# A decoder layer on one core: the first block's x in two parts, projection weights by halves of the heads, and more of the first block's jobs placed in the stream

## What was changed

The first block's x is loaded and split in two parts of 128 features, each followed by a piece of wv. The pieces of wv, wq and wk are half as wide (512 columns, eight heads): the pieces of the first eight heads come first, then the features' matrix, then the pieces of the other eight. The high part of the first x is now ScalarE's. The second half of the first block's values, the splits of the second half's pieces, and the context products become jobs with times of their own. The keys' constant blocks are made in four parts, by GpSimd as jobs of the stream in place of one pass ahead of it. VectorE clears two banks in place of eight, ahead of its clearing of the cross attention's values. All times of the schedule, of `HOLD` and of `LATER` have new numbers.

```diff
@@ -96,28 +97,29 @@
 
 
 
-ATT = dict(project=(-2.397, -1.539), turn_keys=(2.004, 2.284), q_features=0.91, k_features=0.944,
-           attend=(1.761, 3.758), state=(2.697, 3.71), output=(3.718, 4.667), turn_output=5.579, values_0=2.035,
-           values_1=0.095)
...
-MISC = dict(keys=6.832, tail=8.292, setup=0.909, setup_d=1.015, load_x=1.404, split_x=-3.754, load_stream=11.123,
-            experts_0=-7.69, experts_1=-5.301, rows_in=-1.611, up=1.751, down=4.284)
+ATT = dict(project=(-2.33, -1.562), turn_keys=(2.048, 2.108), q_features=0.938, k_features=0.953,
+           attend=(1.746, 3.725), state=(2.68, 3.713), output=(3.722, 4.674), turn_output=5.522, values_0=1.13,
+           values_1=1.242)
...
+MISC = dict(values=3.155, values_d=0.244, split=0.282, split_d=0.376, context=1.713, keys=2.827, tail=10.896,
+            setup=2.472, setup_d=0.969, load_x=-1.721, split_x=-3.376, load_stream=15.291, experts_0=-7.656,
+            experts_1=-5.12, rows_in=-5.137, up=1.841, down=4.096)
 
 
...
@@ -128,11 +130,16 @@
         jobs.append((when, len(jobs), (kind, b, n)))
 
 
-    for n in (*range(0, 2 * NT, 2), *range(1, 2 * NT, 2)):
+    for n in range(0, 2 * NT, 2):
         put(-9, "values", 0, n)
     put(-9, "project", 0, 0)
     put(-9, "project", 0, 1)
-    put(-9, "context", 0, 0)
+    for c in range(NT):
+        put(MISC["values"] + c * MISC["values_d"], "values", 0, 2 * c + 1)
+
+    for i in range(6):
+        put(MISC["split"] + i * MISC["split_d"], "split", 0, 7 + i)
+    put(MISC["context"], "context", 0, 0)
     last = H * NBLK + 4
...
@@ -608,8 +615,11 @@
         turned_k = signal("turned_k", H); qf_done = signal("qf_done", PAIRS); kf_done = signal("kf_done", PAIRS)
         st_done = signal("st_done", H); att_done = signal("att_done", H); o_done = signal("o_done", H)
         yt_done = signal("yt_done", PAIRS)
-        xs_loaded = signal("xs_loaded", 1, 16)
-        x_high = signal("x_high"); x_low = signal("x_low")
+
+        xs_first = [signal(f"xs_first{k}", 1, 16) for k in range(KD)]
+        xs_loaded = xs_first[KD - 1]
+        x0_high = signal("x_high"); x0_low = signal("x_low")
+        x_high, x_low = x0_high.after(KD - 1, 1), x0_low.after(KD - 1, 1)
         v_kept = signal("v_kept", 2 * NT)
         p_low = signal("p_low", H); p_sq = signal("p_sq", H)
...
@@ -660,14 +670,21 @@
         out_stored = [signal(f"out_stored{r}", 1, 16) for r in range(2)]
 
 
-        pieces = [(wv[0:P, :], w_v[:, 0, 0, :], w_v[:, 1, 0, :], yT_stage[:, 0:1024]),
-                  (wv[P:D, :], w_v[:, 0, 1, :], w_v[:, 1, 1, :], yT_stage[:, 1024:2048]),
-                  (wq[0:P, :], w_q[:, 0, 0, :], w_q[:, 1, 0, :], yT_stage[:, 2048:3072]),
-                  (wq[P:D, :], w_q[:, 0, 1, :], w_q[:, 1, 1, :], yT_stage[:, 3072:4096]),
-                  (wk[0:P, :], w_k[:, 0, 0, :], w_k[:, 1, 0, :], xq_stage[:, 0:1024]),
-                  (wk[P:D, :], w_k[:, 0, 1, :], w_k[:, 1, 1, :], xq_stage[:, 1024:2048]),
-                  (None, None, None, full_stage[:, 0:NF])]
-        QKV_PIECES = FEAT_PIECE = len(pieces) - 1
+        pieces = []
+        for half in range(2):
+            cols = slice(PIECE * half, PIECE * half + PIECE)
+            for w, parts, stage in ((wv, w_v, yT_stage[:, 0:2048]), (wq, w_q, yT_stage[:, 2048:4096]),
+                                    (wk, w_k, xq_stage[:, 0:2048])):
+                for k in range(KD):
+                    at = PIECE * (KD * half + k)
+                    pieces.append((w[P * k:P * k + P, cols], parts[:, 0, k, cols], parts[:, 1, k, cols],
+                                   stage[:, at:at + PIECE]))
+            if half == 0:
+                FEAT_PIECE = len(pieces)
+                pieces.append((None, None, None, full_stage[:, 0:NF]))
+
+        FIRST_V, FIRST_Q, FIRST_K, LAST_V, LAST_Q, LAST_K = 1, 3, 5, 8, 10, 12
+        QKV_PIECES = len(pieces) - 1
         for half in range(2):
...
@@ -769,26 +786,28 @@
                         sp.dma_start(to, part).then_inc(ctx_stored.sem, 16)
                 if e == EXPERTS:
                     sp.wait_ge(*ctx_stored(0, n_ctx))
-                    sp.wait_ge(*xk_const(0, 2))
+                    sp.wait_ge(*xk_const(0, NG))
                     load_context(0)
 
-            sp.dma_start(x_stage[:, :, :], xT[:, :, 0:TB]).then_inc(xs_loaded.sem, 16)
-            for n in range(FEAT_PIECE + 1):
+            for k in range(KD):
+                sp.dma_start(x_stage[:, k, :], xT[:, k, 0:TB]).then_inc(xs_first[k].sem, 16)
+                load_piece(k)
+            for n in range(KD, QKV_PIECES + 1):
                 load_piece(n)
...
-            sp.wait_ge(*zeros_v(0, 1))
+            sp.wait_ge(*zeros_v(0, 2))
             for b in range(B):
                 sp.dma_start(xv_scr[b], xv[:, :, :, :]).then_inc(zero_stored.sem, 16)
-            for n in (7, 8):
-
-                sp.wait_ge(*w_high(0, n - 2))
-                sp.wait_ge(*w_low(0, n - 2))
+            for n, keys in ((QKV_PIECES + 1, FIRST_K), (QKV_PIECES + 2, LAST_K)):
+
+                sp.wait_ge(*w_high(0, keys + 1))
+                sp.wait_ge(*w_low(0, keys + 1))
                 load_piece(n)
...
@@ -802,8 +821,12 @@
                     sp.dma_start(rows_in[b][first:first + P, :], zero_row[:, n + 1:n + 1 + RW]
                                  ).then_inc(spare_zeroed.sem, 16)
                 elif kind == "load x":
-                    sp.wait_ge(*x_high(b - 1, 1))
-                    sp.wait_ge(*x_low(b - 1, 1))
+                    if b == 1:
+                        sp.wait_ge(*x0_high(0, KD))
+                        sp.wait_ge(*x0_low(0, KD))
+                    else:
+                        sp.wait_ge(*x_high(b - 1, 1))
+                        sp.wait_ge(*x_low(b - 1, 1))
                     sp.dma_start(x_stage[:, :, :], xT[:, :, bass.ts(b, TB)]).then_inc(xs_loaded.sem, 16)
...
@@ -957,15 +980,20 @@
                 pool.affine_select(out=pick[:, :], in_=pick[:, :], compare_op=ALU.not_equal, fill=1.0, base=-first,
                                    pattern=[[-1, NE]], channel_multiplier=1).then_inc(consts.sem, 1)
                 done += 1
-            pool.memset(xk[:, :, :], 0.0).then_inc(xk_const.sem, 1)
-            pool.wait_ge(*xk_const(0, 1))
-            pool.affine_select(out=xk[:, :, 0:GN].rearrange("p g (j n) -> p g j n", j=GH),
-                               in_=xk[:, :, 0:GN].rearrange("p g (j n) -> p g j n", j=GH),
-                               compare_op=ALU.not_equal, fill=-MAX_SCALE, base=-96,
-                               pattern=[[-GH, NG], [-1, GH], [0, CTX]], channel_multiplier=1).then_inc(xk_const.sem, 1)
+            def key_blocks(m):
+
+                part = xk[:, 2 * m:2 * m + 2, :]
+                pool.memset(part, 0.0).then_inc(xk_const.sem, 1)
+                pool.wait_ge(*xk_const(0, 2 * m + 1))
+                own = part[:, :, 0:GN].rearrange("p g (j n) -> p g j n", j=GH)
+                pool.affine_select(out=own, in_=own, compare_op=ALU.not_equal, fill=-MAX_SCALE,
+                                   base=-96 - 2 * m * GH, pattern=[[-GH, 2], [-1, GH], [0, CTX]],
+                                   channel_multiplier=1).then_inc(xk_const.sem, 1)
 
             for kind, b, n in ORDER["gpsimd"]:
-                if kind == "project":
+                if kind == "setup" and 4 <= n < 4 + NG // 2:
+                    key_blocks(n - 4)
+                elif kind == "project":
...
@@ -1038,17 +1066,22 @@
                     act.activation(split_to(e)[:, 0, :], fs_in[:, e % 2, :], ACT.Copy,
                                    scale=W_SCALE).then_inc(fs_high.sem, 1)
 
-            for n in range(4):
+            for k in range(KD):
+                act.wait_ge(*xs_first[k](0, 1))
+                act.activation(x_split[:, 0, 0, k, :], x_stage[:, k, :], ACT.Copy).then_inc(x0_high.sem, 1)
+                split_piece(k)
+            for n in range(KD, FEAT_PIECE):
                 split_piece(n)
-            for n, (half, c) in enumerate(itertools.product(range(2), range(NT))):
-                keep_values(0, 2 * c + half)
-                if n + 4 <= QKV_PIECES:
-                    split_piece(n + 4)
+            for c in range(NT):
+                keep_values(0, 2 * c)
+            split_piece(FEAT_PIECE)
 
             for kind, b, n in ORDER["scalar"]:
                 bank = bank_of(kind, b, n) if kind in ON_PSUM else None
-                if kind == "values" and b:
+                if kind == "values" and (b or n % 2):
                     keep_values(b, n)
+                elif kind == "split":
+                    split_piece(n)
                 elif kind == "setup":
...
@@ -1185,12 +1218,11 @@
 
         @block.vector
         def _(dve):
+            dve.memset(neg_half[:, :], -0.5).then_inc(v_ones.sem, 1)
+            dve.memset(w_feat_low[:, :, :], 0.0).then_inc(zeros_v.sem, 1)
+            for bank in (KEY_BANK, VALUE_BANK):
```

(92 more changed lines are left out.)

## The program it belongs to

```python
def _favor_plus(x, W):
    sq = 0.5 * jnp.sum(x * x, axis=-1, keepdims=True)
    return jnp.exp(x @ W - sq) * INV_SQRT_NF
...
q, k, v = (heads(Wq), heads(Wk), heads(Wv))
qp = _favor_plus(q, W_feat)
kp = _favor_plus(k, W_feat)
y = _causal_linear_attention(qp, kp, v)
y = y.transpose(0, 2, 1, 3).reshape(Bb, Tt, H * HD)
return y @ Wo
```

```python
att = jax.nn.softmax(jnp.einsum('bhtd,bhnd->bhtn', q, k) * scale, axis=-1)
att = att.reshape(b, HEADS, 2, t, n)
att = att[:, :, 0] - lam * att[:, :, 1]
out = jnp.einsum('bhtn,bhnd->bhtd', att, v)
...
x = _layernorm(x + _L0_attn_ref(x, ...))
x = _layernorm(x + _L0_xattn_ref(ctx_1024, x, ...))
x = _layernorm(x + _L0_ffn_ref(x, ...))
```

## Baseline

| | before |
|---|---|
| time, median of 3 runs | 838.53 us (837.47 to 842.37) |
| time of the profiled execution | 841.74 us |
| its span in the profile | 840.0 us |
| TensorE matmul busy | 754.7 us (90%) |
| VectorE busy | 536.9 us (64%) |
| ScalarE busy | 432.6 us (52%) |
| GpSimd busy | 271.0 us (32%) |
| mean granted TensorE clock | 0.951 of full |

### Profiler output for the unedited kernel

The page is one execution under the profiler, slowest core; times in us unless marked ns, Lnnn a source line. Parts: engine busy times, 40 slices in busy tenths (PEclk is TensorE's granted clock), DMA queues, the critical chain, the costliest instruction groups (busy, mean ns, idle before and its releaser), DMA issues.

```text
span 840.0 us, 24178 instructions
## 1 busy us (share of the span) xinstructions
PE 754.7 (90%) x9544; PEld 522.7 (62%) x9544; DVE 536.9 (64%) x1513; ACT 432.6 (52%) x880; POOL 271.0 (32%) x320
## 2 busy tenths in 40 slices
PE   5989999999999997999999789997378888989994
PEld 2556667666766754677677356776355676766553
DVE  7486854687476674855676664488367536673597
ACT  4877865457665352466644327631044645655232
POOL 5321211011331118033110531301514254346873
PEclk9999999999999998899999879999589998899998
DMA  8246566050000014102000510353554123331552
GB/s 292 101 126 191 172 115 205 2 173 2 3 3 2 2 41 155 33 4 65 2 2 2 159 44 2 134 171 110 191 170 135 43 82 120 109 120 77 210 180 100
DMA packets 55181, 80.78 MB, mean 96 GB/s; under 512 B 12576, under 2 KB 43424, under 8 KB 54560
## 3 DMA queue, kind: packets, MB, share of 16 engines
q1 hardware_dynamic: 48416, 62.71, 24.3%
q0 software_dynamic: 5376, 15.47, 4.7%
q10 hardware_dynamic: 1280, 1.05, 0.5%
HBM read 42.65 MB, written 33.41 MB: 91 GB/s over the span
## 4 chain that ended last, share of the span: by engine, by line
PE 65%; DVE 18%; issue 5%; ACT 3%; another core or an unknown queue 3%; DMA 2%; SPq 2%; ACTq 1%; DVEq 0%
PE ps L1682 30%; PE ps L1690 13%; PE ps L1781 5%; PE ps L1797 3%; PE ps L1907 3%; PE ps L1762 2%; DMA late_mem<-ffn_w 2%; PE ps L1892 2%; PE ps L1825 2%; DVE st L1331 1%; DVE rows L1352 1%; PE ps L1984 1%; DVE xmax L1526 1%; PE ps L1798 1%
## 5 line engine op out<-in xcount | busy, mean ns | idle before, releaser
L971 POOL TENSOR_TENSOR qk<-square,qk 128x512 f16<-128x512 f32 x64 | 75.9, 1187 | 271.4 <-ACT qk L1063 271.3
L1690 PE MATMUL ps<-attn_mem 128*64 128x65 f32 x1920 | 94.1, 225 | 4.1 <-issue 4.1
L1690 PEld LDWEIGHTS ps<-attn_mem 128*64 128x64 f32 x1920 | 78.8, 138 | 27.1 <-issue 25.8
L1682 PE MATMUL ps<-x_split,w_qkv 128*128 128x512 f16 x384 | 94.4, 383 | 0.9 <-DVE qk L1488 0.9
L993 POOL DMA_INDIRECT rows_out<-attn_mem,dest x64 | 61.8, 966 | 79.9 <-ACT attn_mem L1164 65.0
L1066 ACT ACTIVATE attn_mem<-ps 128x512 f32<-128x512 f32 x64 | 37.0, 594 | 66.1 <-PE ps L1762 65.9
L986 POOL DMA_INDIRECT rows_in<-rows,slot_i x48 | 46.4, 966 | 76.1 <-DVE slot_i L1425 63.0
L1104 ACT ACTIVATE prob<-ps 128x512 f32<-128x512 f32 x96 | 54.2, 601 | 30.6 <-PE ps L1907 18.3
L1682 PE MATMUL ps<-attn_mem,w_qkv 128*128 128x128 f16 x512 | 54.5, 235 | 17.0 <-issue 12.1
L1488 DVE SCALAR_TENSOR_TENSOR qk<-ps,qk 128x512 f16<-128x512 f32 x64 | 43.8, 684 | 38.3 <-ACT square L1060 38.0
L1526 DVE TENSOR_REDUCE xmax<-ps 128x4 f32<-128x308 f32 x128 | 52.6, 469 | 18.8 <-PE ps L1892 9.8
(11 more groups left out here) (310 smaller groups left out, 1899.0 us busy)
## 6 DMA issues: line engine op xcount, KB each, us to landing
attn_mem<-rows_in SPq DMA_DIRECT2D x64, 144.0 KB
late_mem<-ffn_w SPq DMA_DIRECT2D x17, 384.0 KB, 3.7
rows_in<-zero_row SPq DMA_DIRECT2D x32, 144.0 KB, 4.2
up_split<-late_mem SPq DMA_DIRECT2D x16, 256.0 KB, 2.6
x_stage<-xT SPq DMA_DIRECT2D x4, 512.0 KB
down_split<-late_mem SPq DMA_DIRECT2D x16, 128.0 KB, 3.2
rows<-x SPq DMA_DIRECT2D x4, 512.0 KB, 4.7
xq<-late_mem SPq DMA_DIRECT2D x32, 64.0 KB
```

What stands on the lines that cost most here:

```text
L971: pool.tensor_tensor(parts[:, 3, :], square[:, n % 2, :], parts[:, 2, :], ALU.subtract).then_inc(p_sql.sem, 1)
L1682: ins = pe.matmul(dst, lhs(i), rhs(j), start=first and n == 0, stop=last and n == 2)
L1690: ins = pe.matmul(dst[at:at + COLS, :], lhs[:, at:at + COLS], rhs, start=start, stop=stop)
```

## Timing with the edit

Run time went down by 3.1%.

| | before | after |
|---|---|---|
| time, median of 10 runs | 840.28 us (837.0 to 844.46) | 814.58 us (810.79 to 821.39) |
| ratio after / before | | 0.9692, 95% interval 0.9659 to 0.9725 |
| time of the profiled execution, its span | 841.74, 840.0 us | 808.34, 806.6 us |
| TensorE matmul busy, of the span | 754.7 us | 737.6 us |
| TensorE without a matmul | 85.3 us | 69.0 us |

What follows compares the result with a forecast made beforehand. The prediction took TensorE, busy for 754.7 of 840.0 us, to set the time. From 838.5 us it took 1.7 us for an earlier first matmul and 2.5 us of idle time, giving 834.3 us, range 827 to 841.

Steps and rivals of the forecast that it cites:

- Every later job has a new place too: Jobs after the first 50 us: little to win from 105 to 315 us; no term in the sum.
- a few us: From 525 to 630 us TensorE idles 24 us, which could move either way by this much.
- idle time was priced once: First 50 us: two kinds of TensorE idle time shrink by 1.7 and 2.5 us; TensorE's work stays the same.
- The term for the first matmul: Kernel start: fewer bytes needed first and a shorter cast let TensorE start near 7.7 us, 1.7 us sooner.
- The term for the idle time from 35 to 50 us: Moved jobs let the first projections' casts begin about 9 us sooner; 2.5 of 4.3 us TensorE idle time goes.
- the second half's values and context products are needed by nobody at 15 to 30 us: From 15 to 30 us TensorE does these early while ScalarE and VectorE have room, 9.8 and 6.6 us busy of 15.
- The way to the other side: From 525 to 756 us a router, maxima or gather wait blocks TensorE, about 8 us, for 843 us; no own chance.

## Afterwards

### Why the prediction was wrong

The forecast was 834.3 us, with 827 to 841 us as its range, and 19% for faster by over 1%. Measured were 814.58 us, 3.1% less than before. The direction was right; the size was not.

**The main cause.** The change has two parts, and the forecast priced one. The new times for all jobs give most of the gain: put alone on the old start they gave a ratio to the kernel before of 0.9735 (0.9654 to 0.9816) by the two shorter of four executions and 0.9815 by the median of all four, 16 to 22 us. The new start alone, with the old times, gave 0.9894 (0.9823 to 0.9966), 836.9 against 843.8 us on that chip, 7 to 9 us. Both together give 0.9692, 25.7 us. What the new times do is seen between 320 and 540 us: TensorE was idle there for 14.4 us at a mean granted clock of 0.94; with the new start alone it is 14.5 us and still 0.94, with the whole change 7.7 us and 0.99. Between the same pieces of work (the middle of the third block's projections and the end of the last block's) the kernel after gains 20 of the 33.4 us that separate the two profiled executions. Over the same work the new times alone gained 12.2 us and the new start alone lost 0.9 us, in one execution each.

**The step that failed: "Every later job has a new place too", priced at nothing.** The sum had 1.7 and 2.5 us, both from the first 50 us, and left the order of the other 790 us at zero, with "a few us" either way from 525 to 630 us. It looked at the stretch from 105 to 315 us, where TensorE idles for 1.8 of 210 us, and was right that little was to win there: the lead is 6.7 us at the first block's last row maximum (186.9 against 193.5 us) and 8.9 us at 289 us. It passed over 315 to 525 us, where the profile before showed clock figures of 8 and 7 tenths and TensorE busy for only 37.4 of the 45 us from 300 to 345 us and 36.2 of the 45 us from 465 to 510 us. A row of a waiting TensorE at the lower clock is where a new order has something to win.

**The second step that failed: idle time was priced once.** TensorE is without a matmul for 85.3 us before and for 69.0 us after, 16.3 us less; its matmuls, the same 9544, take 754.7 and 737.6 us, 17.1 us less. Most of the second part is the clock. TensorE was granted the lower of its two levels (1.2 in place of 2.4 GHz) for 81.5 us before and 48.5 us after, and matmuls ran in 55.6 and 28.8 us of that. Half of the difference, 13.4 us, is what the clock gave back, by this estimate; 3.7 of the 17.1 us stay unexplained. The Trainium skill (TensorE: Matmul & The Clock Gate, section Terms) puts the penalty of throttled time at that time times one minus the granted share, which is half here. The trace agrees only in the total: the rule gives 16.5 us less for the 33.1 us less at half clock, but in 26.0 and 19.6 us of that time no matmul ran. That idle time can bring the lower clock about was tried by itself: with four waits of 2.78 us put into TensorE's queue from 107 to 174 us, where the kernel after had held the full clock, each wait was followed by a window of 3.2 to 3.9 us with a mean clock of 0.50 to 0.57, and that block ended 15.7 us later for 11.1 us of waits (16.3 us, less 0.6 us that the start was late). So these waits cost 1.4 times their length in that block. The kernel with them took 829.3 us, ratio 0.9831 (0.9774 to 0.9887) against 0.9692 without, which is 11.7 us (some 6 to 17), so over the whole kernel it isn't shown that they cost more than themselves. Nor does each wait bring the lower clock: the wait for y of 2.6 us in the kernel before, at 48 us, was followed by full clock.

**The term for the first matmul was mis-sized: 1.7 us forecast, 4.1 us measured.** It moved from 9.40 to 5.32 us. The forecast had taken the landing for a matter of bytes: 512 KB had come by 6.96 us before, so the 512 KB needed first would come near 7.0 us. But the first load of 512 KB had landed 6.2 us after its issue (0.81 to 6.96 us), and the first load of 256 KB lands 2.9 us after it (0.81 to 3.69 us), the piece of wv by 4.54 us. The casts took 0.63 us each, as forecast (about 0.6 us). Two stand in front of the first matmul now, since ScalarE makes the high part of x too.

**The term for the idle time from 35 to 50 us was nearly right: 2.5 us of 4.3 us forecast, 3.7 us measured.** TensorE's idle time there fell from 4.3 to 0.6 us, the wait for y from 2.6 to 0.6 us, and ScalarE is busy from 15 to 30 us for 14.84 in place of 9.78 us. The first projections' casts were to begin 9 us sooner and did, at 15.3 in place of 24.2 us. The start's two terms come to 7.8 us in the trace, against 4.2 us forecast; measured with the old times the start was worth 7 to 9 us, with an interval of 3 to 15 us that holds the forecast too.

**That the second half's values and context products are needed by nobody at 15 to 30 us was right.** Put back ahead of the stream, with all else new, the kernel took 830.7 us, ratio 0.9846 (0.9771 to 0.9921), some 13 us over the whole change. With weights in halves those values would also stand before their own weights are split: TensorE waited 3.7 us for them at 12.2 us, and the mean granted clock from 10 to 20 us was 0.83 in place of 1.00. Its first projection ended at 25.0 us, where the kernel before had it at 24.8 us, so the 4.1 us that the loads in halves had won were gone. That 13 us are what moving the jobs is worth isn't shown: the other times were made for the moved jobs, and its profiled execution fell from 13.3 to 24.2 us behind the kernel after long past the first block, between 234 and 535 us.

**The way to the other side did not come.** The forecast feared a router, maxima or gather wait of 8 us from 525 to 756 us, for 843 us (its own sum, 834.3 and 8, is 842.3). The lead over the kernel before is 28.8 us at the last block's last projection, 26.9 us at its last attention output, and 33.4 us at the end. With the tail's old times alone put back the kernel took 824.3 us, ratio 0.9777 (0.9718 to 0.9836), so the tail's new times are worth about 7 us, with intervals that overlap a little. The 24 us of idle time from 525 to 630 us, which the forecast let move by a few us either way, changed little: behind the last attention output TensorE is idle for 49.3 us before and 47.9 us after.

**What stays open.** Which of the new numbers makes the difference isn't settled. Old times for the chains of cross attention, router and dispatch among the new times of the attention gave 860.6 us, ratio 1.0233 (1.0178 to 1.0288), slower than the kernel before; that run had mismatched times and isolates nothing beyond that the sets belong together. The reverse, old attention times among new chain times, wasn't tried. The parts of the new start (loads, halves, fewer bank clears, key blocks in parts) weren't tried one by one. How the gain of the new times splits between idle time and clock when they stand alone is open too.

### What to carry to other kernels

A change that sets the order of every job anew is priced over the whole span: list the stretches where the bounding engine waits or runs at the lower clock, and give each a share, up or down, in the sum and in the range. Price TensorE's idle time with what the clock may take behind it: four inserted waits cost 0.4 times their length on top in one block, and over the whole kernel 16.3 us less idle time went with 13.4 us less lost to the lower clock. When weights are loaded in halves, the jobs that need the second half have to move behind it in the same change, or they wait for it at the head of the queue.

### What the runs showed of the hardware

- Four waits of TensorE of 2.78 us, put in where the engine was busy before and behind, each had a stretch of 3.4 us at half clock right behind them or within 1.3 us. Not every wait has: in the kernel before, waits of 2.59 us (up to 50.2 us) and 2.60 us (up to 571.7 us), and in the kernel after one of 2.71 us (up to 544.8 us), had the full clock for the next 4.8 to 5.3 us. A single wait of 1.24 us at 125 us in after was followed by none.
- Not all time at half clock falls on matmuls: of 81.5 us before and 48.5 us after, 55.6 and 28.8 us had matmuls in them.
- A first load of 512 KB had landed 6.2 us after its issue (before), a first load of 256 KB 2.9 us after it (after), each with other loads issued right behind.
